# A fused token embedding, attention and expert kernel: another order of work inside the joint step

**Profile.** The page is one execution under the profiler, slowest core; times in us unless marked ns, Lnnn a source line. Parts: engine busy times, 40 slices in busy tenths (PEclk is TensorE's granted clock), DMA queues, the critical chain, the costliest instruction groups (busy, mean ns, idle before and its releaser), DMA issues. The chain is left out here.

```text
span 1819.0 us, 45219 instructions
## 1 busy us (share of the span) xinstructions
PE 1553.3 (85%) x13769; PEld 1349.3 (74%) x13769; DVE 1157.7 (64%) x3867; ACT 1093.0 (60%) x2756; POOL 801.2 (44%) x672
## 2 busy tenths in 40 slices
PE   7899989989889989889988767763899999899994
PEld 6898878878778878778877545542788777777774
DVE  5465556677777677767777587763666555555553
ACT  1477756777767777767786656661455444444442
POOL 0011101133323333323323324454788888888887
PEclk9999999999999999999999778876999999999998
DMA  3333322233333333323332153436788888888886
GB/s 98 109 91 90 91 66 80 86 118 115 118 102 115 112 120 114 117 91 121 112 102 88 65 175 126 129 112 192 128 142 141 142 141 141 136 143 140 142 141 91
DMA packets 175271, 212.99 MB, mean 117 GB/s; under 512 B 21440, under 2 KB 148544, under 8 KB 174912
## 3 DMA queue, kind: packets, MB, share of 16 engines
q1 hardware_dynamic: 121856, 139.03, 26.2%
q0 software_dynamic: 53184, 71.08, 23.2%
HBM read 100.68 MB, written 109.35 MB: 115 GB/s over the span
## 5 line engine op out<-in xcount | busy, mean ns | idle before, releaser
L1478 POOL DMA_INDIRECT out<-y_all,row_at x284 | 451.6, 1590 | 116.2 <-issue 56.0
L1453 POOL TENSOR_TENSOR k4acc<-k4acc,k 128x256 f32<-128x256 f32 x124 | 92.1, 743 | 652.2 <-ACT k L791 652.2
L278 PE MATMUL bank<-w_tok,x_hi 128*128 128x256 f32 x1024 | 313.4, 306 | 22.9 <-DVE m_at L1177 8.2
L1459 POOL DMA_INDIRECT xs_rows<-xrow,slot_u x256 | 255.7, 999 | 151.3 <-issue 75.4
L280 PE MATMUL bank<-w_tok,x_hi 128*128 128x256 f32 x1024 | 293.2, 286 | 0.0
L279 PE MATMUL bank<-w_tok,x_lo 128*128 128x256 f32 x1024 | 293.2, 286 | 0.0
L895 ACT ACTIVATE g_all<-bank,col 128x256 f32<-128x256 f32 x284 | 119.1, 470 | 211.7 <-PE bank L280 211.7
L278 PEld LDWEIGHTS bank<-w_tok,x_hi 128*128 128x128 f32 x1024 | 199.6, 195 | 29.9 <-issue 21.2
L279 PEld LDWEIGHTS bank<-w_tok,x_lo 128*128 128x128 f32 x1024 | 200.1, 195 | 0.6
L280 PEld LDWEIGHTS bank<-w_tok,x_hi 128*128 128x128 f32 x1024 | 199.3, 195 | 0.0
L278 PE MATMUL bank<-xT_all,w 128*128 128x256 f16 x568 | 156.9, 276 | 20.0 <-issue 18.8
(11 more groups left out here) (226 smaller groups left out, 4613.3 us busy)
## 6 DMA issues: line engine op xcount, KB each, us to landing
x_raw<-x_in SPq DMA_DIRECT2D x128, 288.0 KB, 2.9
xg_all<-xs_rows SPq DMA_DIRECT2D x142, 258.0 KB, 3.4
h_rows<-h_a SPq DMA_DIRECT2D x128, 128.0 KB, 1.7
h_b<-h_rows SPq DMA_DIRECT2D x128, 128.0 KB, 2.8
out<-h_b SPq DMA_DIRECT2D x128, 128.0 KB, 2.8
xs_rows<-xnT SPq DMA_DIRECT2D x18, 258.0 KB, 3.6
out<-y_all,row_at POOLq DMA_INDIRECT x284
xs_rows<-xrow,slot_u POOLq DMA_INDIRECT x256, 2.9
```

The costliest lines, as they stand in the source:

```text
L278: eng.matmul(o, hi, w_hi, start=first, stop=False, skip_group_check=free)
L1453: pool.tensor_tensor(k4acc[:, p, :], k4acc[:, p, :], k4[:, t % 2, :], ALU.add).then_inc(k4_added, 1)
L1459: pool.indirect_dma_start(xs_rows[x], bass.IndirectOffsetOnAxis(slot_u[:, t // 4 % 2, t % 4, x:x + 1], 0), xrow[:, t % RING, :].bitcast(F3 ...
L1478: pool.indirect_dma_start(out, bass.IndirectOffsetOnAxis(row_at[:, r, hh:hh + 1], 0), y[r][:, hh * D:hh * D + D], None, compute_op=ALU.add)\
```

**Old kernel.**

| | before |
|---|---|
| median of 3 runs | 1817.26 us |
| the profiled execution's own time | 1821.28 us |
| its span | 1819.0 us |
| instructions | 45219 |
| TensorE (PE) busy | 1553.3 us, 85% of the span |
| VectorE (DVE) busy | 1157.7 us, 64% |
| ScalarE (ACT) busy | 1093.0 us, 60% |
| GpSimd (POOL) busy | 801.2 us, 44% |
| mean granted TensorE clock | 0.947 of full |

**Computes.**

```python
# x (4, 64, 512, 64); all float32
xf = jnp.fft.rfft(patches, axis=-2, norm='ortho')          # patches of 16, stride 8, edge padded
h = concat([xf.real, xf.imag]) @ W.T                       # (4, 4096, 256)

xn = layernorm(h)
q, k, v = split(xn @ W_qkv + b_qkv)
q = q - mean(q); k = k - mean(k)
k2 = l2_normalize(k*k / (sum(k*k) + 1e-7), axis=tokens)
q2 = l2_normalize(q*q / (sum(q*q) + 1e-7), axis=features)
kv = einsum('bnc,bnd->bcd', k2, v)
h = h + (v + einsum('bnc,bcd->bnd', q2, kv) / sqrt(N)) @ W_out + b_out

t = layernorm(h)
rw, re = top_k(softmax(t @ router_w.T), 2); rw = rw / sum(rw)
h = h + t + sum over the two experts e of rw_e * (gelu(t @ w1[e] + b1[e]) @ w2[e] + b2[e])
```

**Change tried.** It moves calls in the three engines' lists of one step and gives the turned rows another place. On TensorE a joint step ran embed (with turn_2 in its middle), turn, add_kx, products, keys, and then the calls of every fourth step; it now runs embed, turn_2, route or ranks, keys, products, add_kx, turn, queries and the rest. turn_2 writes the second half of bank 0, beside the embedding, instead of the bank of product 2. ScalarE and VectorE follow with their copies and splits. The router's logits, ranks and places move to other steps of four: the ranks from the end of step 3 to the start of the next step 0, the placing from step 0 to step 1.

```diff
 
         LAST = (B - 1) * TILES
-        LAST_TURN = LAST - 6
-
         def p2_at(u):
...
 
             return half(3 if u >= LAST and u % 2 else 7, 0)
-
-        def turn_2_at(t):
-
-            return half(1 if t >= LAST_TURN else 6, 0).bitcast(F16)
 
...
                     pe.wait_ge(xnT_lo_made, t)
                 if t >= ALONE:
-                    pe.wait_ge(k2_made, t - 1)
+                    pe.wait_ge(k2_made, t)
                 for d in range(DC):
...
 
             def keys(t):
-                ahead = t + 2 if ALONE <= t + 1 < ALL else t + 1
-                pe.wait_ge(xnT_hi_made, ahead)
-                pe.wait_ge(xnT_lo_made, ahead)
+                pe.wait_ge(xnT_hi_made, t + 1)
+                pe.wait_ge(xnT_lo_made, t + 1)
                 if t >= 1:
...
                 if u >= 1:
                     pe.wait_ge(p2_used, p_free(u))
-                if u >= 6:
-                    pe.wait_ge(xn2T_made, min(u - 5, LAST_TURN))
                 for c in range(DC):
...
             def turn_2(t):
                 pe.wait_ge(xn2_lo_made, t + 1)
-                if t < LAST_TURN:
-                    pe.wait_ge(p2_used, t + 6)
-                else:
-                    pe.wait_ge(k2_made, ALL)
+                pe.wait_ge(h_kept, min(t + LEAD + 6, ALL))
+                if t >= 1:
                     pe.wait_ge(xn2T_made, t)
-                o = turn_2_at(t)
+                b, k = chain_at(t + LEAD + 6)
+                if k == 7:
+                    pe.wait_ge(kxT_kept, b + 1)
+                if k == 8:
+                    pe.wait_ge(m_ready, b + 1)
+                o = half(0, 1).bitcast(F16)
                 for x in range(4):
...
                 if g >= 1:
                     pe.wait_ge(h_kept, g)
+                if g >= LEAD + 7:
+                    pe.wait_ge(xn2T_made, g - LEAD - 6)
                 b, k = chain_at(g)
...
                     hi, lo = x_hi[:, par, at:at + P], x_lo[:, par, at:at + P]
                     mm = three(pe, o, hi, lo, w_tok[:, 0, k, :], w_tok[:, 1, k, :], k == 0, k == KC - 1)
-                    if k == KC // 2 - 1 and g >= LEAD + 6:
-                        turn_2(g - LEAD - 6)
                 mm.then_inc(h_made, 1)
...
                 pe.wait_ge(kx_kept, b + 1)
                 pe.wait_ge(h_kept, min(b * TILES + TILES + 7, ALL))
+                if b >= 1:
+                    pe.wait_ge(xn2T_made, (b + 1) * TILES - LEAD + 1)
                 for c in range(DC):
...
                 pe.wait_ge(kxT_kept, b + 1)
                 pe.wait_ge(h_kept, min(b * TILES + TILES + 8, ALL))
+                if b >= 1:
+                    pe.wait_ge(xn2T_made, (b + 1) * TILES - LEAD + 2)
                 for c in range(DC):
...
                 if s < ALL:
                     embed(s)
-                if s >= ALL and u - 6 < LAST_TURN:
+                if s < ALL and u - 6 >= 0:
                     turn_2(u - 6)
-                if 0 <= s - 4 < ALL:
-                    turn(s - 4)
-                if 0 <= s - 6 < ALL:
-                    add_kx(s - 6)
+                if s % 4 == 2 and 0 <= u - 10 < ALL:
+                    route((u - 10) // 4)
+                if s % 4 == 0 and 0 <= u - 12 < ALL:
+                    ranks((u - 12) // 4)
+                if 0 <= s - 5 < ALL:
+                    keys(s - 5)
                 if 0 <= u < ALL:
                     product_1(u)
                     product_2(u)
-                if LAST_TURN <= u - 6 < ALL:
+                if s >= ALL and u - 6 < ALL:
                     turn_2(u - 6)
-                if 0 <= s - 5 < ALL:
-                    keys(s - 5)
+                if 0 <= s - 6 < ALL:
+                    add_kx(s - 6)
+                if 0 <= s - 4 < ALL:
+                    turn(s - 4)
                 if s % 4 == 0 and 0 <= u + 4 < ALL:
                     queries((u + 4) // 4)
-                if s % 4 == 2 and 0 <= u - 10 < ALL:
-                    route((u - 10) // 4)
                 b, k = chain_at(s)
...
                 if s % 4 == 3 and 0 <= u + 1 < ALL:
                     sum_norms((u + 1) // 4)
-                if s % 4 == 3 and 0 <= u - 11 < ALL:
-                    ranks((u - 11) // 4)
                 if s == LATE_COUNT:
...
             def keep_h(g):
                 act.wait_ge(h_made, g + 1)
+                if g >= LEAD + 6:
+                    act.wait_ge(xn2_turned, g - LEAD - 5)
                 if g >= HA:
...
                 if t >= TR:
                     act.wait_ge(logits_made, (t - TR) // 4 + 1)
-                act.activation(xn2T[:, t % TR, :], turn_2_at(t), ACT.Copy).then_inc(xn2T_made, 1)
+                act.activation(xn2T[:, t % TR, :], half(0, 1).bitcast(F16), ACT.Copy).then_inc(xn2T_made, 1)
 
...
                 if s % 4 == 0 and 0 <= u < ALL:
                     root_norms(u // 4)
-                if 0 <= u - 6 < LAST_TURN:
-                    keep_turned(u - 6)
+                if s % 4 == 0 and 0 <= u - 4 < ALL:
+                    act.wait_ge(var2_made, (u - 4) // 4 + 1)
+                    act.activation(sd2[:, :], mv2[:, :, 1], ACT.Sqrt, bias=eps_ln[:, 0:1]).then_inc(sd2_made, 1)
                 if s < ALL:
                     keep_h(s)
-                if 0 <= s - 4 < ALL:
-                    xnT_high(s - 4)
+                if 0 <= s - 5 < ALL:
+                    square_keys(s - 5)
+                if s < ALL and u - 6 >= 0:
+                    keep_turned(u - 6)
                 if 0 <= u - 5 < ALL:
...
                 if 0 <= u + 1 < ALL:
                     q2_high(u + 1)
-                if LAST_TURN <= u - 6 < ALL:
+                if s >= ALL and u - 6 < ALL:
                     keep_turned(u - 6)
+                if s % 4 == 3 and s < ALL:
+                    act.wait_ge(var_made, s // 4 + 1)
+                    act.activation(sd[:, :], mv[:, :, 1], ACT.Sqrt, bias=eps_ln[:, 0:1]).then_inc(sd_made, 1)
+                if 0 <= s - 4 < ALL:
+                    xnT_high(s - 4)
                 if s % 4 == 1 and 0 <= u + 3 < ALL:
...
                 if s % 4 == 2 and 0 <= u + 2 < ALL:
                     q4_high((u + 2) // 4)
-                if s % 4 == 0 and 0 <= u - 4 < ALL:
-                    act.wait_ge(var2_made, (u - 4) // 4 + 1)
-                    act.activation(sd2[:, :], mv2[:, :, 1], ACT.Sqrt, bias=eps_ln[:, 0:1]).then_inc(sd2_made, 1)
-                if s % 4 == 3 and s < ALL:
-                    act.wait_ge(var_made, s // 4 + 1)
-                    act.activation(sd[:, :], mv[:, :, 1], ACT.Sqrt, bias=eps_ln[:, 0:1]).then_inc(sd_made, 1)
-                if 0 <= s - 5 < ALL:
-                    square_keys(s - 5)
                 b, k = chain_at(s)
...
                 dve.wait_ge(p2_made, u + 1)
                 dve.wait_ge(h_in[u % RING], 16 * (u // RING) + 16)
+                dve.wait_ge(r_q_made, u // 4 + 1)
                 dve.scalar_tensor_tensor(out=att[:, u % 2, :], in0=p2_at(u), scalar=r_q[:, u % 4:u % 4 + 1], in1=hi_,
...
                 if k == 6:
                     keep_kx(b)
+                if 0 <= s - 5 < ALL:
+                    xnT_low(s - 5)
                 if 0 <= u - 1 < ALL:
...
                 if s % 4 == 0 and 0 <= u - 4 < ALL:
                     variances(mv2, st2, var2_made)
-                if s % 4 == 0 and 0 <= u - 12 < ALL:
-                    read_ranks((u - 12) // 4)
-                if s % 4 == 2 and 0 <= u + 2 < ALL:
-                    sum_q4((u + 2) // 4)
-                if s % 4 == 3 and 0 <= u - 11 < ALL:
-                    choose((u - 11) // 4)
                 if s == LATE_COUNT + 1:
...
                 if 0 <= s - 4 < ALL:
                     xn_low(s - 4)
-                if s % 4 == 3 and s // 4 + 1 < ALL // 4:
-                    x_low(s // 4 + 1, 3)
+                if s % 4 == 2 and 0 <= u + 2 < ALL:
+                    sum_q4((u + 2) // 4)
                 if s < ALL:
                     h_stats(s)
-                if 0 <= s - 4 < ALL:
-                    xnT_low(s - 4)
                 if s % 4 == 3 and s < ALL:
                     variances(mv, st, var_made)
-                if 0 <= u - 5 < ALL:
-                    xn2_low(u - 5)
-                if 0 <= u + 1 < ALL:
-                    q2_low(u + 1)
-                if s % 4 < 3 and s // 4 + 1 < ALL // 4:
-                    x_low(s // 4 + 1, s % 4)
+                if s % 4 == 0 and 0 <= u - 12 < ALL:
+                    read_ranks((u - 12) // 4)
                 if s % 4 == 0:
...
                             dve.wait_ge(h_added, u - 4)
                         scales(sd2, rstd2, norm_by2, mv2, sd2_made, (u - 4) // 4 + 1, rstd2_made)
-                    if 0 <= u - 12 < ALL:
-                        place((u - 12) // 4)
+                if 0 <= s - 5 < ALL:
+                    key_scale(s - 5)
+                if 0 <= u - 5 < ALL:
+                    xn2_low(u - 5)
+                if s // 4 + 1 < ALL // 4:
+                    x_low(s // 4 + 1, s % 4)
```

(8 more changed lines are left out.)

**Forecast.** TensorE was taken to set the pace of the 88 joint steps, with its idle tenth the only source of gain. Of 71 us in two waits 48 are kept: 1817 - 48 = 1769 us, between 1742 and 1803 us.

**After the run.** The kernel now needs 3.6% less time.

The kernel takes 1753.47 us (median of 4 runs, 1750.53 to 1757.66) against 1818.17 us before (4 runs, 1817.24 to 1826.45). The ratio is 0.9638 with a 95% interval of 0.9612 to 0.9663: 3.6% faster, about 65 us. The profiled execution spans 1752.2 us.

A forecast was written before the change was run, and what follows sets the result against it.

The forecast's parts named there:

- Two waits hold nearly all of it; the change takes both off: Joint steps, TensorE: waits for k_lo (19.0 us) and att (18.3 us) go, 0.81 us a step, 71 us over 88.
- Not all will be kept; 0.55 of 0.81 us a step: Joint steps: estimated 48 us kept, since ACT needs 6.5 of 7.9 us a step and xnT is split late.
- floor of 7.8 us a step: Joint steps: no matmul is removed, so TensorE's least time stays at 7.8 us a step.
- The copy of h and the next embedding become a loop: 1835 us: Joint steps, ACT and DVE: a loop of 8.9 us a step against 8.7, 18 us lost; chance of slower 0.08.
- The tail: the later place costs what the freed bank gives; the expert stage only moves: Steps without embeddings: placing one step later cancels the freed bank's gain; expert stage only starts earlier; no net size.

**Why the prediction was right, and where its reasons were not.**

The forecast was 1769 us, faster, in a range of 1742 to 1803 us; the kernel took 1753.47 us. Direction and range hold, the gain was 65 us where 48 were forecast, and one main reason behind the number was wrong.

**The main cause.** The joint step was held back not by two separate waits but by passes through all three engines that had to close within one step. The keys of a tile waited until the tile turned in the same step had been copied and split out of the bank that both use. The turning of xrow (the rows after the second layer norm) stood in the middle of the embedding and waited for att, the attention's output that VectorE reads out of product 2's bank at the start of the same step. The change gives both more time: the keys come before the turning of the next tile, so that what they need was turned a step earlier, and the turning of xrow comes behind the whole embedding, in a half bank of its own. One without the other gave little or nothing. The kernel before with the turning of xrow and the sum of keys moved, but the keys still behind this step's turned tile, took 1820.88 us (ratio 0.9992). The kernel after with only the turning of xrow put back in the middle of the embedding took 1825.71 us (ratio 1.0022). The whole change took 1753.47 us (ratio 0.9638). The joint steps say it without the rest: 732.7, 738.0, 734.0 and 666.1 us for before, these two, and after. The clock does not explain it: compared where it is at its full level, four steps took 33.2, 32.9, 33.8 and 30.0 us.

The part of xrow's turning is shown directly, by putting it back alone (67.9 us of the joint steps). The part of the keys is shown less directly: with the keys, their lists and xrow's turning as after the change, but the choices of experts at their old places, the joint steps took 694.0 us, 44.0 us less than with the keys still behind this step's tile. These 44.0 us belong to the keys' move together with the order of ScalarE's and VectorE's lists. The wait that went, 29.7 us before the keys, came in one step of four, where VectorE had the choice of experts and the split of the input before the split that the keys needed.

**"Two waits hold nearly all of it; the change takes both off" (71 us): the right lines, the wrong arithmetic.** Adding waits as if each were a price was the step that failed. With the turning of xrow moved alone, its 28.6 us of waits for att went, and 45 us of other waits came; the kernel was 1.9% slower. With the sum of keys (add_kx) moved alone, its 26.6 us of waits for k_lo, the low half of the keys, went and 23.1 us stood before the keys (3.8 us before); the kernel was 0.9% faster, the joint steps 731.7 us against 732.7. Part of that null result is the clock, whose mean over 270 to 920 us was 0.96 instead of 0.99: at the full clock this move took 0.8 us off four steps, 18 us in all. A wait on the engine that sets the pace shows which pass closed last in that step, not what removing it gives: the next pass was nearly as long. That the two waits, 60.6 us over all joint steps (29.7 and 30.9), come near the 66.6 us that these steps gained is in good part luck: the change loosened other passes too, which the sum did not hold.

The 71 us were also taken from a stretch of 400 us that reached 11.7 us past the last embedding: the 46 embeddings took 388.3 us, 8.44 us each and not 8.7, and the two waits in them held 33.5 us and not 37.3.

**"Not all will be kept; 0.55 of 0.81 us a step": mis-sized.** The step went from 8.33 to 7.57 us, 0.76 us kept. ScalarE, named as the limit, was busy 527.5 of 666.5 us (79%), 6.0 us a step where 6.5 were reckoned. It waited for the embedding before copying h only 25 times from 270 to 920 us, 57 times before the change: in most steps it runs behind TensorE and makes that up in a lighter one, as far as these waits show. TensorE is busy 96.9% of the joint steps and is the limit again. The gain even exceeded the two waits: TensorE's idle fell by 51.2 us, and its busy time by another 15.3 us with the same matmuls (660.9 to 645.6). So the "floor of 7.8 us a step" was no floor: the steps ran below it, at 7.57 us, and TensorE's busy time is 645.6 / 88 = 7.3 us of each. The Trainium skill, "Trainium Kernel Development and Optimization", section "Performance Expectations", says that matmul busy time is a poor measure of the distance to the limit, because matmuls are pipelined. This trace agrees: matmuls of 256 columns last 270 to 285 ns each in the records and start 110 to 120 ns apart. So each interruption leaves some 160 ns of busy time that no next matmul overlaps; from 270 to 920 us the waits fell from 61 to 22, which makes 6 us, as an estimate. The rest of the 15.3 us is open.

**"The copy of h and the next embedding become a loop: 1835 us" as the way to the other side.** A slowdown did come, not for the whole change but for a part of it: with only the turning of xrow moved, the kernel took 1850.86 us. But it was not the loop that was feared: from 270 to 920 us the lists of waits have neither the copy of h waiting for the turned rows nor the embedding for their copy. The added waits of TensorE were for k_lo (16.7 us), for xn, the rows of the first layer norm (13.7 us), and marked as issue (15.1 us), most of them before the keys. It is likely, but no run isolates it, that this is so because the copy of the turned rows came between the copies of h and of xnT on ScalarE, in front of the keys. In the whole change ScalarE waited only 5.3 us for the turned rows before copying h.

**"The tail: the later place costs what the freed bank gives; the expert stage only moves."** Near enough: the tail was 4.6 us shorter, the expert stage 5.6 us longer in the profiled execution, where its waits for gathered rows were 39.0 us against 30.6. But the two sides of the tail were larger than thought. Putting the choices back made the tail 11.3 us shorter and the joint steps 27.9 us longer, so moving them is worth 16.6 us net by those two stretches, 13 us by the medians (1766.72 to 1753.47). The clock has a share in both: with the choices put back it stood at its lower level for 27 instead of 10 us of the joint steps, and for 102 instead of 119 us of the tail.

**What the parts are worth in their final company.** With all else as after the change: the place of xrow's turning, behind the embedding and not in its middle, gives 47.8 us of the joint steps while it still uses product 2's bank; its own bank then gives 20.1 us (product 2 otherwise waits 18.7 us for the copy); the choices' places give 27.9 us. They add up to 95.8 us, more than the gain of 66.6 us, another sign that they are not prices to be added. The waits that separate TensorE's writes from the copies of the same bank stand in all kernels here. The Trainium skill, "PSUM — Partial Sum Buffer", section "PSUM bank collisions raise a hardware error", asks for guards by bank and quadrant, even where addresses differ; no run here shows a collision. What the runs show is the price of such guards: sharing product 2's bank cost 20.1 us against sharing the embedding's, where TensorE's list of waits has none for the copy of the turned rows from 270 to 920 us.

**What stays open.** The keys' move was not made alone: with the turning last, the lists of ScalarE and VectorE have to follow it, and the other small moves in them (the square roots, the order of the low halves) were not taken back one by one. An obvious rival was not run either: keys left behind this step's turned tile, with VectorE's choice of experts and split of the input moved behind the split of that tile. Why the granted clock fell more often in some kernels is open too. And the change made a small wait of its own: TensorE now waits 0.52 us once in four steps before the embedding, 9.3 us in all, and in one such step of the timeline (586.22 us) it starts 0.1 us after VectorE has split the next input (x_lo), which the change put later in VectorE's list.

**What to carry to other kernels.**

When several engines run fixed lists in a pipelined step, follow a wait back through the engines until it returns to the engine it began on: if that pass closes within one step, a remedy is to let the result be used one position or one step later. Here it paid in full only once all such passes were loosened. So don't price a wait by its total in the profile, and don't discard a part of a re-timing because it measured nothing or was slower; try the parts together, and look at which wait took the place of the first. Moves that help where one engine is full can cost where it is not (the choices gave 27.9 us in the joint steps and cost 11.3 us in the tail), so a different order for each stage is worth a thought. And compare the granted clock before you call a part worthless: a small gain can hide behind a clock of 0.96 instead of 0.99.

**What the runs showed that was not expected.**

- Two overlapping parts of a change changed the time by -0.08% (xrow's turning and the sum of keys) and +0.22% (all but xrow's turning); the whole gave -3.6%.
- Moving four transposes, 0.4 us together, from the middle of an embedding to its end, into a free half of a bank, made the kernel before 1.9% slower.
- Moving the sum of keys alone took 0.8 us off four steps at the full clock, but the time at the lower clock in the joint steps rose from 14 to 48 us, and they were only 1.0 us shorter.
- A wait that the profile marks as issue, 29.7 us before the keys in 21 pieces, was each time a real wait for a split on VectorE that had ended 0.1 us earlier; the timeline shows it, the table of waits does not.
- TensorE's busy time in the joint steps fell by 15.3 us at the same granted clock (0.99) and with the same matmuls.
